# The k, v, r products one step later in each half on TensorE, and another order in the opening of a fused token-mixing and feed-forward kernel

**Profiler page.** How to read it: one execution, slowest core, us unless ns; L and a number is a source line. 1 busy time by engine, 2 the same in 40 slices (tenths; PEclk the granted TensorE clock), 3 DMA queues, 4 the chain that set the end, 5 groups by cost and what they waited for, 6 DMA issues and landing times.

```text
span 2253.2 us, 29960 instructions
## 1 busy us (share of the span) xinstructions
PE 2176.6 (97%) x10036; PEld 1814.8 (81%) x10036; DVE 1777.3 (79%) x2860; ACT 1189.3 (53%) x1979; POOL 1061.8 (47%) x1043
## 2 busy tenths in 40 slices
PE   6769999999999999999999999999999999999998
PEld 3458888888888888888888888888888888888888
DVE  7678897887878888787888878787987878897522
ACT  5635645455545545554555555455555555555434
POOL 3823354455444445544444554444445444454433
PEclk9779999999999999999999999999999999999999
DMA  8735444443434444353443434444343444434435
GB/s 301 235 99 146 143 119 131 130 126 115 142 109 131 124 122 134 105 144 108 137 130 109 135 104 144 116 135 126 112 130 115 133 123 128 126 108 126 136 117 146
DMA packets 479853, 298.44 MB, mean 132 GB/s; under 512 B 71120, under 2 KB 472656, under 8 KB 479696
## 3 DMA queue, kind: packets, MB, share of 16 engines
q1 hardware_dynamic: 474992, 284.59, 43.2%
q10 hardware_dynamic: 4704, 11.87, 1.5%
HBM read 273.07 MB, written 23.07 MB: 131 GB/s over the span
## 4 chain that ended last, share of the span: by engine, by line
PE 77%; DVE 15%; ACT 6%; issue 2%; DMA 0%; SPq 0%; DVEq 0%; ACTq 0%
PE wide L1849 45%; PE bank L1849 32%; ACT L921 2%; DVE xn L1492 2%; DVE t L1471 2%; DVE xn L1489 1%; DVE t L1476 1%; DVE rr L1592 1%; DVE t L1473 1%; ACT sil L1076 1%; ACT rr L1049 0%; DVE xn L1584 0%; DVE hres L1667 0%; DVE e L1512 0%; ACT xpc L1046 0%
## 5 line engine op out<-in xcount | busy, mean ns | idle before, releaser
L753 POOL TENSOR_TENSOR G<-gt,G 128x512 fp32r<-128x512 f32 (+1 forms) x272 | 379.1, 1396 | 446.6 <-ACT gt L1090 361.8
L1849 PE MATMUL wide<-H,ring 128*128 128x512 f32 (+1 forms) x2176 | 528.7, 393 | 0.0
L1849 PE MATMUL wide<-G,ring 128*128 128x512 f32 (+1 forms) x2176 | 523.5, 391 | 0.1
L1849 PEld LDWEIGHTS wide<-H,ring 128*128 128x128 f32 x2176 | 393.3, 188 | 75.3
L1849 PEld LDWEIGHTS wide<-G,ring 128*128 128x128 f32 x2176 | 392.0, 188 | 74.1 <-DVE gt L1644 0.3
L753 POOL TENSOR_TENSOR H<-gt,H 128x512 fp32r<-128x512 f32 (+1 forms) x136 | 181.0, 1344 | 241.4 <-ACT gt L1090 241.4
L1849 PE MATMUL wide<-hx,ring 128*128 128x512 f32 (+1 forms) x1088 | 261.8, 393 | 3.8 <-DVE hx L1634 2.7
L1849 PE MATMUL bank<-xn,wcs 128*128 128x256 f32 x1024 | 243.7, 381 | 5.0 <-DVE xn L1587 4.7
L1849 PE MATMUL bank<-kk,wcs 128*128 128x256 f32 x1024 | 242.0, 379 | 2.2 <-DVE kk L1603 2.2
L1849 PEld LDWEIGHTS wide<-hx,ring 128*128 128x128 f32 x1088 | 196.7, 190 | 48.4 <-DVE hx L1634 2.9
L1849 PEld LDWEIGHTS bank<-xn,wcs 128*128 128x128 f32 x1024 | 194.1, 190 | 35.6 <-DVE xn L1587 5.4
(11 more groups left out here) (263 smaller groups left out, 3457.7 us busy)
## 6 DMA issues: line engine op xcount, KB each, us to landing
ring<-wlo SPq DMA_DIRECT2D x680, 256.0 KB, 3.2
wcs<-w_cs SPq DMA_DIRECT2D x256, 256.0 KB, 4.2
wlo<-st_hi SPq DMA_DIRECT2D x20, 512.0 KB, 8.2
cin<-c_in SPq DMA_DIRECT2D x64, 128.0 KB, 3.4
st<-h ACTq DMA_DIRECT2D x16, 512.0 KB, 5.9
out<-hres SPq DMA_DIRECT2D x32, 256.0 KB, 3.6
tpq<-tg SPq DMA_DIRECT2D x4, 896.0 KB, 6.6
pq<-tpq SPq DMA_DIRECT2D x62, 52.0 KB, 2.6
```

The costliest lines, as they stand in the source:

```text
L753: eng.tensor_tensor(split_to(u, i, 1), gt[:, i % 2, 0:width(u)], split_to(u, i, 0), ALU.subtract).then_inc(*c_pool.step(f"l{i}"))
L1849: return eng.matmul(out_, w, x, start=start, stop=stop, **kws)
```

**Timings so far.**

- median of 3 runs: 2249.65 us
- lowest, highest: 2249.5, 2255.07 us
- the profiled execution's own time: 2254.96 us
- its span: 2253.2 us
- PE busy: 2176.6 us (97%)
- PEld busy: 1814.8 us (81%)
- DVE busy: 1777.3 us (79%)
- ACT busy: 1189.3 us (53%)
- POOL busy: 1061.8 us (47%)
- mean granted TensorE clock: 0.984

**Computes.**

```python
h = tok(log_dt, inv_A_real, A_imag, B_ri, x, 256)          # (32, 256 tokens, 256 channels)
# attn:
kvr = _layernorm(x, g1, b1) @ W_tm                          # 256 -> 768
k, v = k * tmk + x_prev * (1 - tmk), v * tmv + x_prev * (1 - tmv)
r = sigmoid(r * tmr + x_prev * (1 - tmr))
y = _wkv(time_decay, time_first, k, v);  x = x + r * y
xn = _layernorm(x, g2, b2)
kk = (xn @ W_cm) * cmk4 + xp4 * (1 - cmk4)                  # 256 -> 1024
rr = sigmoid(xn * cmr + xp * (1 - cmr))
x = x + rr * (square(relu(kk)) @ W_cp)                      # 1024 -> 256
h = _layernorm(h + x)
# ffn:
f = silu((h @ w1.T) * s1) * ((h @ w2.T) * s2)               # 256 -> 1024
f = gelu((f @ h1.T) * sh1);  f = gelu((f @ h2.T) * sh2)     # 1024 -> 1024, twice
h = _layernorm(h + (f @ w3.T) * s3)
```

**Patch.** In each half of a unit `kvr()` stands one step later in TensorE's list: behind `k(2, 0)` in the first half, behind `h(3, 1)` in the second. In the opening, chunks 0 and 1 (LayerNorm of part A) and chunk 0 (LayerNorms of part B) take their sums from GpSimd; chunk 1's statistics share the bank of the others; chunk 0's part B goes ahead of chunk 1's part A; the last piece of the weights comes later; VectorE takes `b_res`, `b_center3`, `b_newton3` and `b_result` of chunk 0 earlier in its list; ScalarE's last steps follow; and unit 0 issues its second pair of feed-forward products `w(1)` ahead of the means.

```diff
--- before.py
+++ after.py
@@ -56,7 +56,7 @@
 UNITS = [[0]] + [[i, i + 1] for i in range(1, CH - 1, 2)] + [[CH - 1]]
 NU = len(UNITS)
 WIDE = 2 * TOK
-A_SUM, B_SUM, D_SUM = 4, 3, CH - 2
+A_OWN, B_OWN, D_OWN = (2, 3), (1, 2), (CH - 2, CH - 1)


 COLS = {}
@@ -200,6 +200,10 @@

         def prv(w):
             return w[..., 0:NT]
+
+        def nth(n, own):
+
+            return n - len([i for i in own if i < n])

         def half(w, h):
             return w[:, h * NB:(h + 1) * NB, :]
@@ -828,6 +832,8 @@
                 g_modes(0, 1)
                 pass_part(2, 1)
                 pass_part(2, 2)
+                a_sum(0, 0)
+                a_sum_sq(0, 0)
                 pass_part(2, 3)
                 pass_part(2, 4)
                 pass_part(3, 0)
@@ -840,6 +846,10 @@
                 pass_part(3, 3)
                 pass_part(3, 4)
                 pass_part(4, 0)
+                b_sum(0, 0)
+                a_sum(1, 1)
+                b_sum_sq(0, 0)
+                a_sum_sq(1, 1)
                 pass_part(4, 1)
                 pass_part(4, 2)
                 pass_part(4, 3)
@@ -849,6 +859,8 @@
                 pass_part(4, 4)
                 a_d2(1, 1)
                 b_xx(0, 0)
+                b_sum3(0, 0)
+                b_sum_sq3(0, 0)

             def low_weights():

@@ -869,9 +881,9 @@
                         for i in which:
                             c_low(u, i)

-                A = a is not None and a >= A_SUM
-                B = b is not None and b >= B_SUM
-                D = d is not None and d < D_SUM
+                A = a is not None and a not in A_OWN
+                B = b is not None and b not in B_OWN
+                D = d is not None and d not in D_OWN
                 if B:
                     b_sum(b, b % 2)
                 if A:
@@ -933,14 +945,14 @@
                 b = wide[:, PIECE * (i % 2):PIECE * (i % 2) + PIECE]
                 eng.activation(b, b, ACT.Abs, accum_out=flag[:, i:i + 1]).then_inc(w_nz, 1)

-            def piece(i, scan=True):
+            def piece(i):
                 if i + RING - 2 < NPIECE:
                     load_piece(i + RING - 2)
                 eng.wait_ge(ld_p[i % RING], 16 * (i // RING + 1))
                 if i not in (12, 13) and highs(i):
                     eng.wait_ge(put_h[i % RING], 16 * highs(i))
                 eng.activation(rounded(i), st[:, i % RING], ACT.Copy).then_inc(w_hi, 1)
-                if i >= 1 and scan:
+                if i >= 1:
                     any_low(i - 1)

             def o_x():
@@ -1001,7 +1013,7 @@

             def a_rstd(n, p):
                 after(eng, a_pe, "var", n)
-                rstd(a_act, "lnv", "rstd", n, rs1, S_ST if n < 1 else S_G)
+                rstd(a_act, "lnv", "rstd", n, rs1, S_ST if n < 2 else S_G)

             def a_decay(n, p):
                 after(eng, a_vec, "d11", n)
@@ -1216,15 +1228,14 @@
                 a_log_sum(0, 0)
                 piece(19)
                 piece(20)
-                piece(21, False)
                 a_factors(0, 0)
                 tables(GELU)
                 a_tanh_y(0, 0)
                 a_x(1, 1)
-                any_low(20)
-                a_sq(1, 1)
+                piece(21)
                 b_sq(0, 0)
                 b_prev(0, 0)
+                a_sq(1, 1)
                 tables(LN_EXP)
                 b_rstd(0, 0)
                 a_rstd(1, 1)
@@ -1234,12 +1245,13 @@
                 a_tanh_r(1, 1)
                 b_tanh_r(0, 0)
                 tables(LN_EXP)
-                a_exp(1, 1)
+                a_decay(1, 1)
+                a_log_sum(1, 1)
+                b_sq3(0, 0)
+                b_rstd3(0, 0)
+                a_factors(1, 1)
                 tables(GELU)
                 a_tanh_y(1, 1)
-                b_sq3(0, 0)
-                tables(LN_EXP)
-                b_rstd3(0, 0)

             opening()
             straight(stages)
@@ -1480,12 +1492,12 @@
                 after(eng, a_pe, "mean", n)
                 after(eng, a_pe, "kvr2", n - 1)
                 x = cur(xw[:, p]).rearrange("p (c b) t -> p c b t", c=CT)
-                m = win1(bank[S_ST if n < 1 else S_G][:, 0:TOK]).unsqueeze(1).broadcast_to([P, CT, NB, NT])
+                m = win1(bank[S_ST if n < 2 else S_G][:, 0:TOK]).unsqueeze(1).broadcast_to([P, CT, NB, NT])
                 eng.tensor_tensor(xn[:].rearrange("p c (b t) -> p c b t", t=NT), x, m, ALU.subtract).then_inc(*a_vec.step("xc"))

             def a_norm(n, p):
                 after(eng, a_act, "rstd", n)
-                newton(a_vec, n, rs1, hs1, stat=S_ST if n < 1 else S_G)
+                newton(a_vec, n, rs1, hs1, stat=S_ST if n < 2 else S_G)
                 eng.scalar_tensor_tensor(xn[:], xn[:], -0.5, both(rs1), ALU.mult, ALU.mult).then_inc(*a_vec.step("xn"))
                 after(eng, a_vec, "xn", n)
                 for h in range(CT):
@@ -1713,8 +1725,8 @@
                 wkv_out(0, 0)
                 wkv_val(0, 0)
                 wkv_res(0, 0)
+                b_center(0, 0)
                 a_center(1, 1)
-                b_center(0, 0)
                 b_norm(0, 0)
                 a_norm(1, 1)
                 b_relu(0, 0)
@@ -1726,17 +1738,17 @@
                 b_relu(0, 3)
                 wkv_sum(1, 1)
                 gather_flag()
+                b_res(0, 0)
                 g_v(2, 0)
-                g_v(2, 1)
-                b_res(0, 0)
-                wkv_bb(1, 1)
                 set_flag()
                 b_center3(0, 0)
+                g_v(2, 1)
+                wkv_bb(1, 1)
+                b_newton3(0, 0)
+                b_result(0, 0)
                 wkv_new(1, 1)
                 wkv_aa(1, 1)
                 wkv_gap(1, 1)
-                b_newton3(0, 0)
-                b_result(0, 0)
                 wkv_out(1, 1)
                 wkv_val(1, 1)
                 wkv_res(1, 1)
@@ -1911,8 +1923,8 @@
                 return [cur(half(w, h)) for h in range(CT)]

             def b_mean(n, p):
-                if n >= B_SUM:
-                    after(eng, bs_pool, "sum", n - B_SUM)
+                if n not in B_OWN:
+                    after(eng, bs_pool, "sum", nth(n, B_OWN))
                     xs = [hsB]
                 else:
                     after(eng, x_vec, "x1s", n)
@@ -1923,39 +1935,42 @@
                 stat(S_ST, 0, *xs).then_inc(*b_pe.step("mean"))

             def b_var(n, p):
-                if n >= B_SUM:
-                    after(eng, bs_pool, "sum_sq", n - B_SUM)
+                if n not in B_OWN:
+                    after(eng, bs_pool, "sum_sq", nth(n, B_OWN))
                     xs = [hsB]
                 else:
                     after(eng, b_act, "sq", n)
                     xs = [sqB[:, 0], sqB[:, 1]]
+                if n == 0:
+                    after(eng, a_vec, "xc", 1)
                 stat(S_ST, 1, *xs).then_inc(*b_pe.step("var"))

             def a_mean(n, p):
-                if n >= A_SUM:
-                    after(eng, as_pool, "sum", n - A_SUM)
+                if n not in A_OWN:
+                    after(eng, as_pool, "sum", nth(n, A_OWN))
                     xs = [hs1]
                 else:
                     after(eng, a_act, "x", n)
                     xs = halves(xw[:, p])
                 if n == 1:
-                    after(eng, a_vec, "v1", 0)
-                    after(eng, o_vec, "r", 0)
+                    after(eng, b_vec, "xc", 0)
                 if n >= 2:
                     after(eng, b_vec, "k7", n - 2)
-                stat(S_ST if n < 1 else S_G, 0, *xs).then_inc(*a_pe.step("mean"))
+                stat(S_ST if n < 2 else S_G, 0, *xs).then_inc(*a_pe.step("mean"))

             def a_var(n, p):
-                if n >= A_SUM:
-                    after(eng, as_pool, "sum_sq", n - A_SUM)
+                if n not in A_OWN:
+                    after(eng, as_pool, "sum_sq", nth(n, A_OWN))
                     xs = [hs1]
                 else:
                     after(eng, a_act, "sq", n)
                     xs = [sq1[:, 0], sq1[:, 1]]
-                stat(S_ST if n < 1 else S_G, 1, *xs).then_inc(*a_pe.step("var"))
+                if n == 1:
+                    after(eng, b_vec, "nv", 0)
+                stat(S_ST if n < 2 else S_G, 1, *xs).then_inc(*a_pe.step("var"))

             def d_mean(n, p):
-                if n < D_SUM:
+                if n not in D_OWN:
                     after(eng, d_pool, "sum", n)
                     xs = [hs4[:]]
                 else:
@@ -1976,8 +1991,8 @@
                 stat(S_A, 1, *xs).then_inc(*d_pe.step("var"))

             def b_mean3(n, p):
-                if n >= B_SUM:
-                    after(eng, hs_pool, "sum3", n - B_SUM)
+                if n not in B_OWN:
+                    after(eng, hs_pool, "sum3", nth(n, B_OWN))
                     xs = [hs3[:]]
                 else:
                     after(eng, b_vec, "x2", n)
@@ -1986,8 +2001,8 @@
```

(24 more changed lines are left out.)

**After the run.** New time over old: 0.9911, so faster.

| | before | after |
|---|---|---|
| median of the timed runs (4 each) | 2250.99 us | 2231.70 us |
| lowest, highest | 2249.5, 2255.07 | 2229.81, 2233.02 |
| span of the profiled execution | 2253.2 us | 2231.3 us |

The ratio of the times is 0.9911 with a 95% interval of 0.9900 to 0.9923: the kernel is faster by 0.9%, some 20 us (the medians differ by 19.3). The prediction was 2237 us, in a range of 2229 to 2247.

What follows compares the result with a forecast made beforehand. TensorE was taken to bound the kernel, busy nearly throughout behind the opening. Sum: 2249.65 - 10 + 1 (units) - 3 (first units) - 1 (opening) = 2236.7 us; predicted 2237, 8 times in 10 between 2229 and 2247.

Steps and rivals of the forecast that it cites:

- the units: Second and first halves of units: 10 of 10.5 us of TensorE's waits for the normalised input go, 1 us of new waits comes.
- the first units: Up to 260 us: of the 6.3 us that the k, v, r products wait, some 3 us go by the same move.
- the opening: Opening: chunk 0's feed-forward input some 4 us earlier, chunk 1's recurrence about 2 us, GpSimd's sums nothing net; counted 1 us.
- the later k mix: VectorE's k mix in each half: ends near 1149.4 instead of 1148.3, next product should not wait; 1 us of new waits in all.
- its two steps: Opening: chunk 0's residual ahead of two table builds, input some 4 us earlier; and GpSimd's sums, nothing net.
- The step that failed: Middle of the opening: GpSimd's sums give nothing net; no gain was counted for the reordered work of chunks 0 and 1.
- The strongest way to a slower kernel: 0.7 us of new waits in each of 32 halves (22 us), 3 us more in opening; about 2261 us; chance of slower 0.04.

**Why the prediction was right, with two terms mis-sized.**

The forecast took 13 us off the time before: 9 for the units, 3 for the first units, 1 for the opening. Measured were 19 to 20, so it stands near the fast end of its range, and the terms that were off were too small.

**The main cause.** Of some 20 us, 14.5 come from the k, v, r products one step later: that edit alone in the old kernel took 2237.92 us against 2252.4. In that trace 12.0 us arise in the wide units (those of two chunks) and 2.8 us ahead of them; the wide units became 12.0 us shorter in every kernel with the edit and not by 0.2 us in any kernel without it. The other opening alone brought 4.9 us (2247.48 against 2252.4), and the two add up to 19.4.

**The mechanism in the units was right.** The prediction read 26 waits of at most 0.6 us, 10.5 us together, for the normalised input of the products, and held that eight feed-forward matmuls put ahead of them, about 2 us, would cover each. All 26 are gone. It also asked whether the later k mix on VectorE would stop the next product on TensorE, placed the mix 0.7 us ahead of it and said no: in the trace after it ends at 1134.43 and the product starts at 1135.00.

**The size in the units was low.** It took off 10 us and gave 1 us back for new waits: 9 us, where the wide units gained 12.0. The wide units of before and then of after (start:end, length, then busy time and count of TensorE's matmuls, its weight loads, VectorE, ScalarE, GpSimd; then TensorE's granted clock, share of the DMA, GB/s):

```profile
272.91:2205.00 1932.09, 1920.82 (x8768) 1611.39 (x8767) 1555.10 (x2388) 1021.95 (x1691) 931.67 (x816) 1.00 0.43 124
```

```profile
263.45:2183.60 1920.15, 1918.30 (x8768) 1610.98 (x8767) 1544.44 (x2388) 1022.38 (x1691) 920.78 (x816) 1.00 0.43 125
```

TensorE's idle time fell from 11.3 to 1.9 us. That is 9.4 us, close to the forecast: the 10.5 us of waits went, the profile names no new one, and idle time put down to no wait grew by about 1 us. What the sum lacked is 2.5 us of busy time, with the same number of matmuls. A wait cost more than its idle time. The k, v, r matmuls of before and then of after between 300 and 2100 us (duration min/median/max in ns):

```profile
L1849 PE MATMUL bank<-xn,W_tm x665: 377/379/483, 299.8 to 2060.7; 128*128 128x256 f32 x167
```

```profile
L1861 PE MATMUL bank<-xn,W_tm x648: 377/379/379, 350.0 to 2040.8; 128*128 128x256 f32 x162
```

A matmul that started after a wait took up to 0.48 us instead of 0.38; after, none takes longer than 0.38. For 26 waits that is an estimate of up to 2.7 us. The profile models the ends of matmuls, so the split between idle and busy is rough, but the 12.0 us lie between starts. A unit with two waits, 0.55 and 0.29 us, became 0.95 us shorter and not 0.84.

**The first units: the right number, half of it by luck.** The prediction took 3 us off the 6.3 us that the same products wait up to 260 us. With the move alone the stretch from the end of the opening to the first wide unit fell from 127.7 to 124.9 us, 2.8 us. But those waits fell by 1.9 us only (6.3 to 4.4), and TensorE's idle time in the stretch by 1.3. The other 1.5 us are busy time, and they come from the clock of one group, the 24 k, v, r products in the first half of the first unit. Windows of before, then of the old kernel with the move alone, each with the gap ahead of the products and the products:

```profile
183.92:186.40 2.48, 0.00 (x0) 0.00 (x0) 2.41 (x5) 2.46 (x6) 2.32 (x4) 1.00 0.84 245
186.40:193.19 6.79, 6.79 (x25) 5.70 (x25) 6.58 (x14) 2.65 (x6) 2.73 (x3) 0.75 0.23 65
```

```profile
184.32:185.86 1.54, 0.00 (x1) 0.00 (x1) 1.50 (x4) 1.52 (x3) 1.46 (x3) 1.00 1.10 318
185.86:191.00 5.14, 5.14 (x25) 4.55 (x25) 4.93 (x10) 2.64 (x6) 2.73 (x3) 1.00 0.29 79
```

Behind a gap of 2.48 us they ran at a mean clock of 0.75 and took 7.13 us from the first start to the last end, behind one of 1.54 us at 1.00 and took 5.45. The prediction had no such term.

**The opening was mis-sized: 1 us predicted, 5 us measured.** Of its two steps one was right. In the new opening VectorE takes chunk 0's residual ahead of two table builds; the prediction said 4 us for chunk 0's feed-forward input, 2 us for chunk 1's recurrence behind it, and counted 1 us. With the old order put back the lead on chunk 0 was 4.2 us and what lasted was 1.6 us. The step that failed is what it said of the middle of the opening: that GpSimd's sums "give nothing net", and that it put the reordered work of chunks 0 and 1 at nothing, without a reason. The stretch from chunk 1's transform products to the product that ends the opening's channel mix (the flag's product) became 4.2 us shorter, and that came in two ways.

First, the clock. Windows of before in the same columns (granted clock third from the end), the gap ahead of chunk 1's k, v, r products and the products:

```profile
121.40:123.64 2.24, 0.01 (x2) 0.00 (x1) 2.20 (x4) 0.00 (x0) 2.07 (x4) 0.50 0.29 98
123.64:131.98 8.34, 8.34 (x25) 6.89 (x26) 3.17 (x7) 0.71 (x2) 0.65 (x1) 0.65 0.01 5
```

and of after, the channel product of chunk 0 and then, with no gap, the same products:

```profile
119.81:121.67 1.86, 1.86 (x10) 1.33 (x8) 1.73 (x4) 1.84 (x4) 1.78 (x4) 1.00 0.00 0
121.67:127.12 5.45, 5.45 (x26) 4.83 (x26) 3.69 (x7) 1.56 (x3) 5.14 (x9) 1.00 0.15 50
```

The same 24 matmuls took 8.34 us at a mean clock of 0.65 and 5.45 us at 1.00. The clock has two levels, 0.50 (1.2 GHz) and 1.00 (2.4 GHz), and 0.65 is a mean over both. From their start to the flag's product it is 21.6 us before and 18.9 after, 2.6 of the 4.2 us. Four kernels show what decides it. With the last piece of the weights moved back ahead of the statistics in the new kernel the gap before the products was 0.33 us and they took 5.87; with the statistics of the new opening summed by TensorE the gap was 1.40 us and they took 5.45; with the piece moved late in the old kernel the gap was 4.03 us, the clock fell in it, and they took 8.04. In the old kernel itself the clock was at 0.50 already, behind 4.7 us of idle time ahead of the channel product, and stayed there through a gap of 2.2 us. "TensorE: Matmul & The Clock Gate" of the Trainium skill, part 1, says that the throttled state is the default and that activity releases it. The traces agree: the clock was 0.50 behind the idle time in the old kernel and rose in the course of the products. But not every gap cost the clock: behind 1.40 and 1.54 us at full clock it stayed at 1.00.

Second, the products started 1.5 us sooner (27.3 us behind the transform products instead of 28.9), since VectorE's chain ahead of them was shorter. From chunk 0's first Newton step, which refines the LayerNorm's scale, to the multiplication of chunk 1 by its gain it took 9.0 us before (113.28 to 122.30), 8.3 us with TensorE's own sums (111.86 to 120.17) and 6.1 us after (114.61 to 120.72), with the same instructions. Against that the chain began later in the new opening, 20.3 us behind the transform products instead of 18.5. Three of its instructions before and then after, with what GpSimd did beside them (start, duration, engine, instruction):

```profile
115.15 0.99 DVE L1584 SCALAR_TENSOR_TENSOR xn<-xn,kk 128x512 f32<-128x512 f32 x1
115.67 1.05 POOL L700 TENSOR_TENSOR Zb<-Zb,Zt 128x256 f32<-128x256 f32 x1
116.18 1.39 DVE L1587 TENSOR_SCALAR xn<-xn,prm 128x256 f32<-128x256 f32 x2
117.61 1.59 DVE L1592 SCALAR_TENSOR_TENSOR rr<-xn,prm,rr 128x256 f32<-128x256 f32 x2
```

```profile
116.02 0.70 DVE L1596 SCALAR_TENSOR_TENSOR xn<-xn,kk 128x512 f32<-128x512 f32 x1
116.13 0.77 POOL L792 TENSOR_TENSOR zp<-tg,Z 128x56 f32<-128x56 f32 x1
116.75 0.74 DVE L1599 TENSOR_SCALAR xn<-xn,prm 128x256 f32<-128x256 f32 x2
117.53 0.93 DVE L1604 SCALAR_TENSOR_TENSOR rr<-xn,prm,rr 128x256 f32<-128x256 f32 x2
```

Where GpSimd was at products over 256 columns they took 3.97 us, where it was at table steps over 56 columns 2.37. The new opening with the sums given back to TensorE tells the two ways apart: its products kept the full clock (5.45 us) but started 2.0 us later than in the kernel after, and the stretch took 48.0 us, between 50.4 and 46.2. So what else is new in the opening brought the clock, and the sums brought the earlier start. They seem to matter less by themselves than by what they shift: GpSimd stands waiting for them, and its long instructions come later than VectorE's chain (in the kernel after its 256-column products begin at 121.97 us, before at 114.22). That GpSimd's long instructions stretch VectorE's is argued from the durations, not shown; no run changed those instructions alone. "SBUF — State Buffer" of the Trainium skill, under "Who interferes with whom", says that a VectorE instruction with two SBUF inputs contends with a GpSimd instruction that reads SBUF, that tensor_scalar can contend too, and that the shared ports are an exclusive lock. The durations agree in direction: 0.99, 1.39 and 1.59 us beside the long instructions, 0.70, 0.74 and 0.93 beside the short ones.

**The other side.** The strongest way to a slower kernel, 0.7 us of new waits a half from VectorE's later mixes, did not come: behind 260 us TensorE has no wait for VectorE's mixes at all. Nor did GpSimd's sums cost 3 us: without them the new opening was some 3 us slower up to the first wide unit.

**What to carry to other kernels.**

A wait that comes back in every round of a saturated engine is removed by independent work put between producer and consumer: size the piece against the longest of the waits, and check that what the consumer feeds still arrives in time (here 0.6 us to spare). Count each wait as its idle time plus the longer first instruction behind it.

In a stretch with gaps, price the critical matmuls at the clock that they will be granted, not at the one that they had: with the idle time right ahead of 24 matmuls shortened they gave back 2.6 us in the opening and 1.7 in the first unit, and filling another gap was worth nothing. And a lead gained for one chain lasts only as far as the next thing that the engine needs: 4.2 us became 1.6.

**What was not expected of the hardware.**

The 24 products of chunk 1 took 8.34, 8.04, 5.87 or 5.45 us with the same code, by the idle time that TensorE had just ahead of them and the clock that it held then. A gap of 2.48 us that began at full clock was enough to bring the mean of the next 24 down to 0.75. The same chain of VectorE instructions took 9.0, 8.3 or 6.1 us, as it seems by what GpSimd was doing; I had priced both at their durations before. And the first 90 us, where the weights are loaded and split, vary by up to 4 us (91.98 to 96.05) between profiles of nearly the same code, as much as all that the opening's order won, so that for edits of this size the stretches between landmarks tell more than the times.
